# Second phase of a Mamba, cross-attention and quantised-FFN layer rebuilt: values times Wo once per batch, DMA transposes, a new order with a semaphore per step

### Which function is being tuned?

```python
x = _layernorm(x + x + mamba(rmsnorm(x), ...))          # [2, 2048, 512]: first phase ("mixer" in the kernel)
# second phase, "attention_ffn" in the kernel; ctx_512 has 77 rows per batch
qh = (x @ Wq).reshape(B, N, 16, 64);  kh = (ctx @ Wk)...;  vh = (ctx @ Wv)...
attn = softmax(einsum('bhnd,bhmd->bhnm', qh, kh) * 64 ** -0.5)
x = _layernorm(x + einsum('bhnm,bhmd->bhnd', attn, vh).reshape(B, N, 1024) @ Wo + bo)
h = bitlinear(layernorm(x, g1, n1), w1, b1)      # 512 -> 2048, activations rounded to 8 bits,
h = gelu(h)                                      # weights to -1, 0, 1
h = bitlinear(layernorm(h, g2, n2), w2, b2)      # 2048 -> 512
x = _layernorm(x + h)
```

### What was edited?

The first phase no longer splits Wo. The context values are laid out per pair of heads (VB), and the second phase multiplies them with Wo once per batch into vw, 10 rows of 128 x 512 in two fp16 halves. A chunk's probabilities, scaled by 256 and split into two fp16 halves, are laid out in 10 rows of 128 as well (8 full ones and two that hold the last 26 columns of each pair), turned by one DMA, and multiplied with vw: 30 matmuls of 512 columns in place of 16 transposes, 32 products with the values and 24 matmuls with Wo. x (both halves), the rounded rows and the rounded hidden rows are turned by DMAs too. The norms' shift and scale of c, d and f go from VectorE to ScalarE, with a small step for the shift on VectorE; every step has a semaphore of its own, and each engine has a new order of steps. The W2 bank, x1b, x2b and ob move or change depth. The vw of batch 1 is made first and kept in HBM until chunk 16.

```diff
-ABS, SPLIT, ROUND = (KD * DF + KF * DM) // PIECE, KI * DM // 512, (KD * DF + KF * DM) // PIECE
-PARTS = ABS + SPLIT + ROUND
+ABS, PAUSE, ROUND = (KD * DF + KF * DM) // PIECE, 4, (KD * DF + KF * DM) // PIECE
+PARTS = ABS + ROUND
...
                 for hf in range(2):
                     if b:
-                        pe.wait_ge(S["vput"], hf + 1)
+                        pe.wait_ge(S["vput"], 2 + 2 * hf)
                     else:
                         pe.wait_ge(S["kput"], 6 + 2 * hf)
-                    for k in range(KC):
-                        mm = pe.matmul(pj[hf][0:M_CTX, :], ctxT[:, b, k, :], wv[:, k, hf * 512:(hf + 1) * 512], start=(k == 0), stop=(k == KC - 1))
+                    for i in range(4):
+                        col = (hf * 4 + i) * P
+                        for k in range(KC):
+                            mm = pe.matmul(pj[hf][:, i * M_CTX:(i + 1) * M_CTX], wv[:, k, col:col + P], ctxT[:, b, k, :],
+                                           start=(k == 0), stop=(k == KC - 1))
                     mm.then_inc(S["kv_full"], 1)
...
-        wohi = wide[:, KI * DM:KI * DM * 3 // 2].bitcast(F16).rearrange("p (k n) -> p k n", k=KI)
-        wolo = sb("wolo", [P, KI, DM], F16)
+        vw = sb("vw", [P, 2, ROWS, DM], F16)
+        pp = sb("pp", [P, 2, ROWS * P], F16)
+        PT = sb("PT", [P, 2 * ROWS, P], F16)
+        xT = sb("xT", [P, 2 * KD, P], F16)
+        h2T = sb("h2T", [P, KF, P], BF16)
...
+        def pairs_of(t):
+
+
+            by = t.rearrange("p (j m) -> p j m", j=PAIRS)
+            return by[:, :, 0:P], by[:, :, P:PW]
+
+        def parts_of(s):
+
+            return (pp[:, s, 0:PAIRS * P].rearrange("p (j m) -> p j m", j=PAIRS),
+                    pp[:, s, PAIRS * P:ROWS * P].rearrange("p (j m) -> p j m", j=PAIRS)[:, :, 0:PW - P])
+        turns = range(FIRST_TURN, NCH + LAST_TURN)
...
+            def turn_x(x):
+                if not on(x):
+                    return
+                sp.wait_ge(S["x_lo"], x + 1)
+                after(sp, "scores", x * 3)
+                sp.dma_start(xT[:, :, :], xt.rearrange("p s n -> p (s n)"), transpose=True).then_inc(S["xT_in"], 16)
+
+            def values_in(part):
+                if part == 0:
+                    sp.wait_ge(S["wo_half"], 1)
+                else:
+                    sp.wait_ge(S["wo_full"], EACH)
+                at = slice(part * ROWS // 2, (part + 1) * ROWS // 2)
+                sp.dma_start(vw[:, :, at, :], vw_d[:, :, at, :]).then_inc(S[f"vw_in{part}"], 16)
+
+            def turn_p(x):
+                if not on(x):
+                    return
+                if x == EACH:
+                    values_in(0)
+                sp.wait_ge(S["p_lo"], x * 2 + 2)
+                after(sp, "wo_full", x)
+                sp.dma_start(PT[:, :, :], pp[:, :, :].rearrange("p s n -> p (s n)"), transpose=True).then_inc(S["PT_in"], 16)
+                if x == EACH:
+                    values_in(1)
+
+            def turn_hq(x):
+                if not on(x):
+                    return
+                sp.wait_ge(S["hq_set"], x + 1)
+                after(sp, "f1_full", x * 4)
+                sp.dma_start(hqT[:, :, :], hq, transpose=True).then_inc(S["hqT_in"], 16)
+
+            def turn_h2(x):
+                if not on(x):
+                    return
+                sp.wait_ge(S["h2_set"], x + 1)
+                after(sp, "f2_full", x)
+                sp.dma_start(h2T[:, :, :], h2q[:, :], transpose=True).then_inc(S["h2T_in"], 16)
...
+            for m in turns:
+                late_weights(m)
+                load(m + 2)
+                turn_p(m - 1)
+                turn_h2(m - 5)
+                store(m - 8)
+                turn_x(m + 1)
+                turn_hq(m - 2)
+                if m == 0:
+                    values_out()
             for s in range(2):
...
+            for m in turns:
+                divided(m - 2)
+                power_f(m - 9)
+                power_e(m - 5)
+                power_c(m - 3)
+                residual(m)
+                hidden_gain(m - 5)
+                power_d(m - 3)
+                hidden_bias(m - 5)
+                biased(m - 3)
...
+            def fold_values(b):
+
+                pe.wait_ge(S["wo_in"], 16)
+                for i in range(ROWS):
+                    g, dst = value_part(b, i)
+                    pe.wait_ge(S["fold_lo"], g - 3)
+                    if i < PAIRS:
+                        mm = pe.matmul(dst[:, :], VB[:, b, i, 0:P], wo[:, i, :], start=True, stop=True)
+                    else:
+                        for r in range(4):
+                            j = (i - PAIRS) * 4 + r
+                            mm = pe.matmul(dst[r * 32:(r + 1) * 32, :], VB[:, b, j, P:VW], wo[:, j, :], start=True, stop=True)
+                    mm.then_inc(S["fold_full"], 1)
...
+            def output_product(x):
+                if not on(x):
+                    return
+                pe.wait_ge(S["PT_in"], 16 * (x + 1))
+                after(pe, "c_sum", x)
+                if x == 0:
+                    pe.wait_ge(S["fold_lo"], 2 * KFOLDS + 2 * ROWS)
+                elif x == EACH:
+                    pe.wait_ge(S["vw_in0"], 16)
+                for k in range(ROWS):
+                    if x == EACH and k == ROWS // 2:
+                        pe.wait_ge(S["vw_in1"], 16)
+                    pe.matmul(wo_bank[:, :], PT[:, k, :], vw[:, 0, k, :], start=(k == 0), stop=False)
+                    pe.matmul(wo_bank[:, :], PT[:, k, :], vw[:, 1, k, :], start=False, stop=False)
+                    mm = pe.matmul(wo_bank[:, :], PT[:, ROWS + k, :], vw[:, 0, k, :], start=False, stop=(k == ROWS - 1))
+                    if x == EACH - 1 and k == ROWS // 2 - 1:
+                        mm.then_inc(S["wo_half"], 1)
+                mm.then_inc(S["wo_full"], 1)
+            turn_wq()
+            for k in range(KD):
+                fold_keys(0, k)
+            for m in turns:
+                output_product(m - 2)
+                scores(m, 0)
+                second_product(m - 6)
+                scores(m, 1)
+                first_product(m - 3, 0)
+                scores(m, 2)
+                first_product(m - 3, 1)
+                first_product(m - 3, 2)
+                first_product(m - 3, 3)
+                if m == 0:
+                    fold_values(1)
+                elif m == 1:
                     for k in range(KD):
+                        fold_keys(1, k)
+                    fold_values(0)
...
+            def p_high(x):
+                if not on(x):
+                    return
+                act.wait_ge(S["p_done"], x + 1)
+                if x == 0:
+                    act.wait_ge(S["const_set"], 2)
+                after(act, "PT_in", 16 * x)
+                for dst, src in zip(parts_of(0), pairs_of(pr[:, x % 2, :])):
+                    act.activation(dst, src, ACT.Copy, scale=PSCALE).then_inc(S["p_hi"], 1)
+
+            def c_normed(x):
+                if not on(x):
+                    return
+                act.wait_ge(S["c_shift"], x + 1)
+                act.activation(x2[:, x % 2, :], x2[:, x % 2, :], ACT.Identity, scale=rs["c"][:, 0:1], bias=sh["c"][:, 0:1]).then_inc(S["c_norm"], 1)
...
+            for m in turns:
+                exponentials(m - 1)
+                f_normed(m - 9)
+                d_normed(m - 3)
+                gelu(m - 4)
+                squares(m - 4)
+                p_high(m - 1)
+                d_whole(m - 3)
+                hidden_norm(m - 4)
+                c_normed(m - 2)
+                hidden_whole(m - 5)
+                x_high(m + 1)
...
+            def x_low(x):
+                if not on(x):
+                    return
+                dve.wait_ge(S["x_hi"], x + 1)
+                dve.tensor_tensor(xt[:, 1, :], xa[:, x % 2, :], xt[:, 0, :], ALU.subtract).then_inc(S["x_lo"], 1)
+            def p_low(x):
+                if not on(x):
+                    return
+                for i, (dst, src, hi) in enumerate(zip(parts_of(1), pairs_of(pr[:, x % 2, :]), parts_of(0))):
+                    dve.wait_ge(S["p_hi"], x * 2 + i + 1)
+                    dve.scalar_tensor_tensor(out=dst, in0=src, scalar=PSCALE, in1=hi, op0=ALU.mult, op1=ALU.subtract).then_inc(S["p_lo"], 1)
...
+            for m in turns:
+                minus_maxima(m - 1, 2)
+                hidden(m - 4, 1)
+                d_mean(m - 3)
+                f_mean(m - 8)
+                d_var(m - 3)
+                f_var(m - 8)
+                x_low(m)
+                hidden(m - 4, 2)
+                d_shift(m - 3)
+                hidden(m - 4, 3)
+                exp_sums(m - 1)
+                d_gain(m - 3)
+                exp_inverse(m - 1)
+                d_bias(m - 3)
+                d_max(m - 3)
+                f_added(m - 7)
+                d_clip(m - 3)
+                e_mean(m - 4)
+                d_inverse(m - 3)
+                hidden_max(m - 5)
+                d_scale(m - 3)
```

(279 more changed lines are left out.)

778 lines of the change are left out of this document (272 added, 506 removed).

### Where does the old version spend its time?

The page is one execution under the profiler, slowest core; times in us unless marked ns, Lnnn a source line. Parts: engine busy times, 40 slices in busy tenths (PEclk is TensorE's granted clock), DMA queues, the critical chain, the costliest instruction groups (busy, mean ns, idle before and its releaser), DMA issues. The chain is left out here.

```text
span 2579.5 us, 45188 instructions
## 1 busy us (share of the span) xinstructions
PE 2477.8 (96%) x16389; PEld 1476.7 (57%) x16450; DVE 2189.3 (85%) x4035; ACT 1796.9 (70%) x2820; POOL 1073.0 (42%) x1236
## 2 busy tenths in 40 slices
PE   7999999999999999999999999979999999999984
PEld 4555566566566566556656656655555555555542
DVE  7999788888888889989978888656899999999986
ACT  7887587587687578667857757623777777777764
POOL 1223233233233222333323323312677777777762
PEclk9999999999999999999999999989999999999987
DMA  6553343332344254244333224223000000000000
GB/s 189 174 185 140 123 151 127 123 135 105 124 152 131 75 181 147 100 172 144 112 111 127 94 95 148 78 85 124 13 25 22 22 25 21 21 25 22 18 13 17
DMA packets 95869, 251.23 MB, mean 97 GB/s; under 512 B 10144, under 2 KB 37920, under 8 KB 86560
## 3 DMA queue, kind: packets, MB, share of 16 engines
q1 hardware_dynamic: 95648, 248.35, 27.9%
HBM read 212.14 MB, written 36.18 MB: 96 GB/s over the span
## 5 line engine op out<-in xcount | busy, mean ns | idle before, releaser
L993 DVE SCALAR_TENSOR_TENSOR m_xbc<-m_raw,m_cw,m_xbc 128x512 f32<-128x512 f32 x960 | 809.9, 844 | 142.5 <-ACT m_xbc L762 121.3
L214 PE MATMUL m_pj<-m_xs,wide 128*128 128x512 f16 x1536 | 583.3, 380 | 0.7 <-ACT m_xbc L762 0.7
L216 PE MATMUL m_pj<-m_xs,wide 128*128 128x512 f16 x1536 | 582.9, 379 | 0.0
L215 PE MATMUL m_pj<-m_xs,wide 128*128 128x512 f16 x1536 | 582.7, 379 | 0.0
L422 POOL COPY m_tails<-m_raw 128x3 f32<-128x3 f32 x320 | 92.5, 289 | 748.9 <-ACT m_xbc L762 748.6
L761 ACT ACTIVATE m_raw<-m_pj 128x512 f32<-128x512 f32 x320 | 188.9, 590 | 191.0 <-PE m_pj L216 190.5
L216 PEld LDWEIGHTS m_pj<-m_xs,wide 128*128 128x128 f16 x1536 | 150.4, 98 | 181.7 <-issue 0.8
L767 ACT ACTIVATE m_xbc<-m_xbc 128x512 f32<-128x512 f32 x320 | 200.9, 628 | 75.1 <-DVE m_xbc L993 73.8
L762 ACT ACTIVATE m_xbc<-m_pj,m_cb,m_cw 128x512 f32<-128x512 f32 x320 | 246.6, 771 | 0.0
L214 PEld LDWEIGHTS m_pj<-m_xs,wide 128*128 128x128 f16 x1536 | 153.5, 100 | 160.8 <-issue 8.1
L215 PEld LDWEIGHTS m_pj<-m_xs,wide 128*128 128x128 f16 x1536 | 150.5, 98 | 152.3 <-issue 0.8
(11 more groups left out here) (245 smaller groups left out, 5552.6 us busy)
## 6 DMA issues: line engine op xcount, KB each, us to landing
wide<-parts SPq DMA_DIRECT2D x56, 1536.0 KB, 8.2
m_cumB<-cums SPq DMA_DIRECT2D x64, 512.0 KB, 3.8
m_ecB<-ecums SPq DMA_DIRECT2D x128, 128.0 KB, 3.0
parts<-wide SPq DMA_DIRECT2D x8, 1536.0 KB, 7.9
m_xin<-in_x SPq DMA_DIRECT2D x8, 1024.0 KB, 11.5
m_xr<-in_x SPq DMA_DIRECT2D x8, 1024.0 KB, 7.3
late<-in_w1T SPq DMA_DIRECT2D x16, 512.0 KB, 5.3
x<-m_xr SPq DMA_DIRECT2D x32, 256.0 KB, 2.0
```

The costliest lines, as they stand in the source:

```text
L214: eng.matmul(out, ahi(k), bhi(k), start=(k == 0), stop=False)
L215: eng.matmul(out, ahi(k), blo(k), start=False, stop=False)
L216: mm = eng.matmul(out, alo(k), bhi(k), start=False, stop=(k == n - 1))
L993: dve.scalar_tensor_tensor(out=acc, in0=raw[t % 2][:, k:k + T], scalar=cw[:, ch:ch + 1, k], in1=acc, op0=ALU.mult, op1=ALU.add).then_inc(S ...
```

### How fast was the old version?

| what | value |
|---|---|
| profiled execution | 2581.26 us, span 2579.5 us, mean granted clock 0.988 |
| busy in the span | PE 96%, DVE 85%, ACT 70%, POOL 42% |
| 1900 to 2200 us: busy of 300 us | PE 296.68, DVE 273.93, ACT 222.73, POOL 218.80; PE clock 1.00, DMA share 0.07 |
| 2200 to 2500 us: busy of 300 us | PE 289.68, DVE 268.23, ACT 220.46, POOL 221.19; PE clock 0.99, DMA share 0.06 |
| DMA of 1536.0 KB, HBM to SBUF (wide<-parts) | 8.2 us from issue to landing, x56 |

### Did it help?

Run time went up by 6.1%.

The changed kernel takes 2739.36 us (median of 4 runs, 2738.79 to 2741.68) beside 2581.17 us for the one before: a ratio of 1.0613, interval [1.0595, 1.0631], that is 158 us slower. The forecast was 2549 us.

The account below looks back on a forecast made before the run. VectorE was to become the limit, at 21.7 us a chunk with some waits. 2581 us, less 67 us for the chunks, plus 35 us for fill and drain, gave 2549 us, range 2495 to 2595 us.

Parts of the forecast that it names:

- the sum of VectorE's work: Second phase, VectorE: steps lost and gained leave about 21 us of about 22 us a chunk, making VectorE the limit.
- three small steps: Second phase, VectorE: added beside the low half of the probabilities (estimated 1.9 us); no time of their own was given.
- the average distance of chunks: Second phase: 21.7 us a chunk with some waits, in place of 23.87 us, so 67 us less over 31 distances.
- The strongest way to the other side: Turning DMAs at a third of the plain rate, in one queue: 25 us a chunk, kernel near 2660 us; slower overall 0.18.
- a plain transfer: Turned operands, 1.57 MB a chunk: 1.5 MB lands plainly in 8.2 us, so they fit if turning costs little more.
- TensorE's turning and value products: Second phase, TensorE: 16 transposes and 32 value products a chunk go; the columns left take an estimated 19.4 us.
- The fill: Before the chunks: 20 rows of values times Wo in fp32, evictions and a 2.6 MB store cost some 25 us.
- The part behind the last chunk's attention: End of the kernel: a deeper drain, with gain and bias on GpSimd instead of VectorE, costs some 10 us.
- the loop of waits with VectorE: Second phase: a chain mostly through GpSimd repeats after 24.19 us; a turn between most GpSimd steps and readers opens it.

### Why was the prediction wrong?

**The main cause.** The kernel is slower because VectorE, its fullest engine, waits inside its own steps for GpSimd: 8.5 of the 29.47 us between chunks are spent under two long GpSimd steps. Two shift steps (minus mean times inverse deviation, one element per partition), written as scalar_tensor_tensor with both tensors in SBUF, start right behind GpSimd's gain and bias of the 2048 hidden columns (4.64 and 4.51 us) and take 4.46 and 4.33 us in place of 0.15 us. With gain and bias cut to 128 of 2048 columns, VectorE's program unchanged, chunks follow at 21.4 us and the kernel takes 2508 us, 2.9% *less* than before the change; with gain and bias whole but in four pieces it takes 2610 us, and no shift step is over 1.26 us. The first of these leaves work out, so it measures the price of the waits and is no version of the kernel; the second leaves nothing out and makes GpSimd's work longer. With both steps moved whole onto VectorE, 4.9 us more a chunk for the engine that is the limit, the kernel takes 2685 us, 55 us less than the changed one.

This is what the Trainium skill, "SBUF — State Buffer", section "Who interferes with whom", says: VectorE and GpSimd share one pair of SBUF ports, a VectorE instruction with two SBUF inputs contends with a GpSimd instruction that reads SBUF, and so does a tensor_scalar in a two-port mode; whoever is first keeps the pair for the whole instruction. The traces agree: the 128x1 steps with two SBUF inputs wait, the rounding of 2048 fp32 columns waits (4.87 us in place of 1.27 us) once nothing ahead of it does, and steps that read PSUM and reductions do not. The mode of an instruction stands in no row.

**The step that failed** was the sum of VectorE's work. It took each engine's durations from the trace of before, added "three small steps" for the shifts at next to nothing, and left "about 21 us" as VectorE's need and 21.7 us as the average distance of chunks, where 28.18 us were measured. As a sum of work it was close, and by about 1 us too high: 20.96 us are left when the waits under gain and bias are taken off, but 1.07 us of these are a third wait, of the low half of the probabilities under GpSimd's x + bo (the chunk's rows plus the output bias), so the work is 19.9 us. That 21.37 us were measured with gain and bias narrow, so near to the 21.7 us forecast, is in part luck: too much work and too little waiting nearly cancel. What it did not ask is *beside what* each step runs in the new order. The durations of before had been measured in an order in which, during GpSimd's 9 us of gain and bias, VectorE ran only steps that read PSUM, reductions and statistics. The new order gave that property up, and no duration of the old trace could show it.

**It was no matter of that one instruction.** With the shift written as a tensor_scalar the shift fell to 0.20 us and the kernel only to 2687 us, since the rounding of the hidden rows and VectorE's own gain and bias of the FFN's input, next in line, waited in its place (3.60, 1.58 and 0.95 us a chunk). It is the placement under GpSimd's long steps that costs.

**The strongest way to the other side was the wrong one.** The forecast gave the turning DMAs a chance to end near 2660 us. They take 4.8, 4.2, 3.1 and 2.4 us each (median from issue to landing), 14.5 us a chunk, more than the 8.2 us that was taken from a plain transfer, but nearly off the path: in the changed kernel TensorE's weight loads waited 9.9 us for them in 400 us, its matmuls 98.7 us for VectorE. They did become a wait of the matmuls, 50.6 us in 400 us, when the gain and bias were put on VectorE. The time did come out on the side to which the forecast had given 0.18, for another reason.

**What was right.** TensorE's turning and value products are gone and it is no limit (223 of 300 us busy). The fill starts the stream of chunks 22.8 us later, where 25 us were forecast. The part behind the last chunk's attention grew by 4.0 us, where 10 us were forecast. The direction without the waits was right as well: with gain and bias narrow the 31 distances average 20.93 us, which makes 31 x (23.87 - 20.93) = 91 us less than before, the stream starts 21.5 us later and the part behind it is 5.7 us shorter, in all 75 us. But that run also takes GpSimd's two long steps out of the loop of waits with VectorE, 24.19 us a chunk before, which the new order was to open. With GpSimd's work whole, 24.9 us were the best, and GpSimd was then busy for 243 of 300 us.

**What stays open.** No kernel with all the work reached 21 us. Whether an order exists that keeps every VectorE step that can be held out of GpSimd's 9 us was not tried, nor was the one-input shift together with GpSimd's steps in pieces.

### What carries over to other kernels?

When steps are put in a new order, list for VectorE which steps read two SBUF tensors or are wide fp32 SBUF-to-SBUF tensor_scalars, and look in the timeline at what GpSimd runs beside each; a duration from the old trace holds only for the old neighbours. An instruction whose record is far longer than its shape (one element, 4.4 us; 208 columns longer than 1024) is a wait inside the instruction, and an engine that is busy for 99% of the time may be waiting. Keep such steps out from under long GpSimd steps, or cut the GpSimd steps: taking the waiting instruction away only hands the wait to the next one.

### What did the runs show of the hardware that was not expected?

- A VectorE step of one element per partition was held for 4.46 us by a GpSimd step of 4.64 us, and counted as busy for all of it. GpSimd pays too: x + bo took 2108 ns (median) in place of 1273 ns beside the low half of the probabilities.
- It goes the other way too: with gain and bias on VectorE, a GpSimd step of one element per partition took 2.60 us beside VectorE's gain of 2.59 us, and 0.55 us at its shortest.
- The same arithmetic as tensor_scalar with a pointer scalar in SBUF, in the same place, took 0.20 us.
- DMA transposes of 128 rows of 2-byte values from SBUF to SBUF landed in 2.4 us (512 columns), 3.1 us (1024), 4.2 us (2048) and 4.8 us (2560). The Trainium skill, "Advanced Engine Details and Errata", section "X-Bar Transpose (TRN2)", calls them as fast as regular DMAs; the one size that can be compared agrees roughly, 256 KB turned in 3.1 us beside 2.8 us for the plain load of a chunk's 256 KB from HBM.
